# The place of the head fold in the last step of a sampled-neighbour aggregation

### Which function is being tuned?

```python
scores = jnp.where(mask, pri, neg_inf)          # pri = -node number
vals, idx = jax.lax.top_k(scores, 25)
feats = jax.vmap(lambda x, i: x[i])(X, idx)
agg = jnp.where(valid[..., None], feats, neg_inf).max(axis=2)
agg = jnp.where((degree <= 25)[..., None], jnp.maximum(agg, 0.0), agg)
out = jax.nn.relu(jnp.concatenate([X, agg], -1) @ W + b)
x = layernorm(x + out)
```

### What does the change do?

In the step of n = 7 the call of `reduce_head` moves from behind the merges and layer norms of element 6 to the place ahead of them that it has in steps 1 to 6. No instruction is added or taken away.

```diff
@@ -1207,7 +1207,7 @@
                         expand(step, 0, NG)
                         load_flag(n + 1, 1 - side)
                         make_index(step, n + 1, 1 - side)
-                        reduce_head(step, n, side)
+                    reduce_head(step, n, side)
                 if not late:
                     make_perm(step, n + 2)
                 if first:
@@ -1221,8 +1221,6 @@
                     merge_first_rows(n - 1, 1)
                     for h in range(2):
                         layer_norm(step, n - 1, h)
-                if last:
-                    reduce_head(step, n, side)
                 if not last:
                     reduce_tiles(step, n, side, EARLY[1])
                     free_rows(step, EARLY[1])
```

### What does the profiler show before the change?

One profiled execution on the slowest core, in us unless ns is written; L12 is line 12 of the kernel. 1 busy time (PEld: TensorE's weight loads), 2 busy tenths in 40 slices (PEclk: granted clock), 3 DMA queues, 4 the chain that ended last, 5 costly groups with the idle time before them and its releaser, 6 DMA issues.

```text
span 380.9 us, 7360 instructions
## 1 busy us (share of the span) xinstructions
PE 261.0 (69%) x2610; PEld 173.6 (46%) x2632; DVE 307.3 (81%) x1054; ACT 173.1 (45%) x220; POOL 256.0 (67%) x256
## 2 busy tenths in 40 slices
PE   0567392289549986598639981998369697399490
PEld 0256382277314942296317740595129344246140
DVE  2496998898887898969898898889887989806845
ACT  1399098926921288518861698133101220131302
POOL 2006787887877787778777777778777777877400
PEclk9999588579687989699969997899969879889898
DMA  7999639972791419951993334243414341543301
GB/s 294 411 402 320 197 137 328 336 252 50 238 348 52 109 47 299 314 147 49 289 305 111 102 109 101 54 106 98 105 48 111 106 110 50 157 107 109 90 4 55
DMA packets 34923, 63.38 MB, mean 166 GB/s; under 512 B 4929, under 2 KB 21569, under 8 KB 34882
## 3 DMA queue, kind: packets, MB, share of 16 engines
q1 hardware_dynamic: 19138, 42.87, 31.9%
q0 software_dynamic: 7680, 15.74, 16.3%
q10 hardware_dynamic: 8064, 4.27, 3.8%
HBM read 58.66 MB, written 4.19 MB: 165 GB/s over the span
## 4 chain that ended last, share of the span: by engine, by line
DVE 64%; PE 17%; issue 8%; ACT 5%; DMA 3%; DVEq 2%; SPq 0%
PE bank L527 14%; DVE perm_t L1034 7%; DVE agg L770 5%; DVE stats L1149 4%; DVE tops L946 4%; DMA raw<-in_adj_t 3%; DVE z L1144 3%; DVE rest L1130 3%; DVE lowest L1136 2%; DVE high L888 2%; ACT mask L655 2%; PE bank L550 2%; DVE near L778 2%; DVE near L948 2%; DVE perm L926 2%
## 5 line engine op out<-in xcount | busy, mean ns | idle before, releaser
L377 POOL DMA_INDIRECT rows<-in_table,index x240 | 254.0, 1058 | 100.9 <-issue 86.2
L527 PE MATMUL bank<-perm_t,agg 128*128 128x512 bf16 x122 | 52.1, 427 | 48.0 <-DVE rank L921 40.1
L527 PE MATMUL bank<-perm_t,rest 128*128 128x512 bf16 x126 | 53.2, 422 | 10.0 <-DVE lowest L1136 9.8
L503 PE MATMUL bank<-bits,perm 128*128 128x128 bf16 x512 | 58.2, 219 | 2.5 <-DVE perm L926 2.5
L504 PE MATMUL bank<-high,perm 128*128 128x128 bf16 x512 | 58.2, 219 | 0.0
L527 PE MATMUL bank<-perm_t,lowest 128*128 128x512 bf16 x128 | 53.6, 419 | 0.1
L503 PEld LDWEIGHTS bank<-bits,perm 128*128 128x128 bf16 x512 | 50.1, 98 | 4.5 <-issue 2.6
L655 ACT ACTIVATE mask<-raw 128x2048 bf16<-128x2048 int32 x26 | 49.7, 1911 | 2.0 <-ACT z L673 1.5
L504 PEld LDWEIGHTS bank<-high,perm 128*128 128x128 bf16 x512 | 50.1, 98 | 0.1
L657 ACT ACTIVATE mask<-mask 128x2048 bf16<-128x2048 bf16 x26 | 49.7, 1910 | 0.8
L527 PEld LDWEIGHTS bank<-perm_t,agg 128*128 128x128 bf16 x128 | 13.6, 106 | 77.6 <-issue 57.9
(11 more groups left out here) (129 smaller groups left out, 474.3 us busy)
## 6 DMA issues: line engine op xcount, KB each, us to landing
raw<-in_adj_t SPq DMA_DIRECT2D x32, 1024.0 KB, 8.1
xt_in<-in_x_t SPq DMA_DIRECT2D x8, 512.0 KB, 3.4
x_in<-in_x SPq DMA_DIRECT2D x8, 512.0 KB
rows<-in_table,index POOLq DMA_INDIRECT x240, 3.1
out<-z ACTq DMA_DIRECT2D x15, 256.0 KB, 2.8
z<-in_x_first SPq DMA_DIRECT2D x1, 512.0 KB, 11.2
cst<-in_const ACTq DMA_DIRECT2D x1, 324.5 KB, 5.0
out<-z SPq DMA_DIRECT2D x1, 256.0 KB, 2.8
```

What stands on the lines that cost most here:

```text
L377: pool.indirect_dma_start(dst, None, table, bass.IndirectOffsetOnAxis(ap=idx, axis=0)).then_inc(done, 16)
L503: nc.tensor.matmul(dst, weights, bits[:, t, :, 0:GB], start=(t == 0), stop=False)
L527: last = nc.tensor.matmul(aggt_ps[h][:, :], part, turned, start=(r == 0 and k == 0), stop=(complete and r == tiles[-1] and k == 2))
```

### What were the times without the change?

| what | before |
|---|---|
| median of three runs | 384.0 us (383.02 to 384.45) |
| the profiled execution, its span | 382.67 us, 380.9 us |
| busy: VectorE, TensorE, GpSimd, ScalarE | 307.3, 261.0, 256.0, 173.1 us |
| chain that ended last: VectorE, TensorE | 64%, 17% of the span |
| busy from 333.3 to 340.0 us: VectorE, TensorE | 0.00, 6.61 us |
| busy from 350.0 to 356.0 us: VectorE, TensorE | 5.43, 2.88 us |
| last gather of element 7: issued, duration | 356.60 us, 0.94 us |

### Did it help?

Faster: a run takes 1.5% less time than it did.

The changed kernel took 378.12 us (median of 4 runs, 376.9 to 379.83) beside 384.09 us for the kernel before on the same chip (4 runs). The ratio is 0.9853, with a 95% interval of 0.9808 to 0.9897, so the change gained about 5.6 us (4.0 to 7.4).

The account below looks back on a forecast made before the run. The prediction took VectorE's order to bound the kernel where the change acts: 5.2 us gained from earlier reciprocals, less 0.5, makes 4.7 us, so 379.3 us, range 377.8 to 381.4.

Parts of the forecast that it names:

- The fold fits into the wait: Last step, VectorE's 6.86 us idle: the head's rows are there at 338.3 or 339.3, the fold ends between 344.0 and 345.0.
- The first merge has slack: Merges of element 6: first merge slips from 340.14, but its readers start only about 345.2; merges and norms lose 0 to 0.8 us.
- The reciprocals start about 5.2 us earlier, behind the square root: Behind the norms: reciprocals wait for the square root ending at 350.51, start at about 350.65 instead of 355.81; 5.2 us gained.
- Half a microsecond comes off for a slip of the merges, a wait for tile 4 and a half clock: Deduction of 0.5 us: merge slip 0 to 0.8, tile 4 wait about a microsecond, mostly hidden, half clock up to 1.4.
- The forecast way to the other side: Head rows landing near 347 us, so the fold holds back both merges and norms: about 386 us; slower had chance 0.03.

### Why was the prediction right, and which term was off?

The main cause of the gain: in the kernel before, VectorE stood idle for 6.86 us until TensorE had turned the first half of element 6, and folded element 7's head only after the norms, for 5.72 us on the chain that ended last. The change puts this fold into the idle stretch, where it puts the norms off by only 0.15 us. From the first `perm_t` of the last step (the comparisons that build the permutation, a mark that all these kernels share) to the first split of the tail the trace shows 29.66 us before and 24.48 after. With the fold moved ahead of the norms but behind both merges, where VectorE has almost nothing left to wait for (0.26 us before), it was 29.41 us, and the kernel took 384.26 us beside 384.55. So it is the idle stretch that pays, not the order against the norms.

- *The fold fits into the wait.* Right, but with more room than was forecast, and part of that is luck. In microseconds after the first `perm_t`, the rows were forecast for 11.3 (or 12.3, if the landing time counts from the end of the gather) and the fold's end for 17.0 to 18.0; the rows were there at 9.96 and the fold ended at 15.50, with 2.35 us of idle left ahead of the second merge. The rows landed 2.8 us after the issue of the head's last gather, not 3.1, and the gather itself was issued at 7.14, not at 8.21 as in the trace before. Two other kernels that are the same up to that gather have it at 8.21 and 5.71, so this is a matter of the execution and not of the change. With 8.21 about 1.3 us of the 2.35 would have been left (an estimate: 2.35 - 1.07), and the fold would still have fitted.
- *The first merge has slack.* Right. It started 13.12 us after `perm_t` before and 15.43 after, but its reader, the weight products, stood in TensorE's order behind the turning of the second half. The norms began 19.25 us after `perm_t` before and 19.40 after. Where the slack ends was shown by doing the fold twice: the norms then began at 22.62 us, and TensorE waited 3.05 us for the first merge.
- *The reciprocals start about 5.2 us earlier, behind the square root.* Right to a tenth: the one that waits for the last square root started 23.67 us after `perm_t` (forecast 23.63, before 28.79), and the first split of the tail moved up by 5.18 us.
- *Half a microsecond comes off for a slip of the merges, a wait for tile 4 and a half clock.* This is the term that was mis-sized: it was forecast as 0.5, with no sum behind it, and measured as about nothing (5.16 us of gain in the trace for 5.2 forecast ahead of it). The norms slipped by 0.15 us. Tile 4 was folded at 360.18 with no wait, 3.65 us after its last gather was issued; that too is partly luck, as the gathers of this execution ran about 1.1 us earlier against VectorE than in the trace before. But a wait of a microsecond would have been hidden, as forecast: the split of tile 4 ended at 361.85, and TensorE came to its products only at 364.48. And the clock was granted at 1.00 in all stretches between 340 and 370 us: TensorE ran without an idle stretch into the tail, which the prediction had left open. The products of tiles 1 and 2, for which it set aside up to 1.4 us of half clock, started every 0.22 us both before and after.
- *The forecast way to the other side*, head rows that land near 347 us and hold back the merges, did not come about; counted from `perm_t`, they landed ten microseconds earlier.

The forecast gain of 4.7 us lies within the measured 4.0 to 7.4 (ratio 0.9853, interval 0.9808 to 0.9897), and so does the trace's own 5.16. The time itself, 378.12 us, stands near the lower end of the forecast range of 377.8 to 381.4, about a microsecond under the forecast of 379.3. Nearly half of that is the mis-sized term; the rest is within the interval of the run times (5.6 us of gain by their ratio, 5.16 in the trace), and its cause stays open.

The clock in the tail is better after the change, but that is not what made the gain. In the kernel before, TensorE had nothing to do for 4.62 us ahead of the tail, the granted clock was 0.71 from 355 to 360 us, and the first six products started every 0.43 us instead of every 0.22. With 21 filler products in place of 3, the kernel before kept a granted clock of 1.00 there and took 384.1 us beside 384.55, ratio 1.0. In the kernel before, those six products ended at 360.22 us and VectorE's split of tiles 1 and 2 at 360.73, so their speed was not on the chain. From the end of that split to the last merges all traces but one show 8.69 us (before: 360.73 to 369.42; changed: 356.64 to 365.33). The exception is the kernel with the fold between merges and norms, with 9.09 us: there TensorE idled 3.65 us, the clock was granted at 0.50 from 355 to 360 us, and the first six products, slow and late, were still running when the split had come, which is where the 0.40 us lie. On when the clock is slow, the Trainium skill says (page "TensorE: Matmul & The Clock Gate", section "What's actually happening") that the slow clock is the default, and activity releases it. The traces here agree: 0.71 after an idle stretch of 4.62 us and 1.00 with the fillers.

### What carries over to other kernels?

In a schedule written by hand, look for an engine that waits at the head of its own queue while work with its inputs ready, or nearly ready, stands behind that wait: here 5.7 us of folding behind a wait of 6.9, although its rows came only 3.6 us into that wait. Such a move is worth the work's length only up to the idle time, and the slack reaches to the first instruction of another engine that really needs the delayed result, not to the end of the wait: the moved fold cost almost nothing, with 2.35 us to spare, and a second one put the norms off by 3.2 us of its 5.4. Before a better clock or a fuller engine is credited with a gain, give it to the old kernel alone; here that gained nothing.

### What did the runs show of the hardware that had not been expected?

GpSimd's gathers take longer beside some of VectorE's work in the last step than beside other work. Beside the `perm_t` comparisons (bf16 from f16) and the splits right behind them, 328 to 334 us in the changed kernel, single gathers took up to 1.28 us, and in the kernel before 1.68 us (issued at 328.73, beside the comparisons) and 1.72 us (issued at 330.71, beside the splits). Beside the moved fold (float32, 338 to 344 us) they took 0.94 to 0.97. The starts say the same: 1.98 and 2.02 us from those two gathers of the kernel before to the next one, and about 1.25 beside the moved fold. So the fold could move under the gathers almost without putting their rows off. The traffic of the DMA engines alone is not the reason: their busy share was 0.66 during the gather of 1.68 us, but 0.18 during the one of 1.72. The Trainium skill (page "SBUF — State Buffer", section "SBUF: two separate sides") describes a port pair that VectorE and GpSimd share and that one of them holds for a whole instruction, VectorE in a 2-port mode among others. The trace agrees in that gathers were lengthened beside some of VectorE's work (1.72 us) and not beside other work (0.94); which instruction held what, no run here shows.
